# Maxima of two wide banks taken in two VectorE operations, each bank's mask behind its own

### What does this kernel compute?

```python
x = x + attn_a(layernorm(x))   # softmax(mask(scores)) @ V, scores from Q, W_cross and shifted K; causal
x = x + ffn(layernorm(x))      # 8 experts, top 2, gelu
x = x + attn_b(layernorm(x))   # softmax(q @ k.T * scale + sliding_mask) @ V, window 128
x = x + ffn(layernorm(x))
# both attentions, per batch and head:
scores = jnp.where(causal, q @ k.T * scale, -inf)
attn = jax.nn.softmax(scores, axis=-1)
out = jnp.einsum('bhqk,bkhd->bqhd', attn, V)
```

### Which lines change?

The wide maximum becomes two operations, one for each bank, and each counts in `a.max`; a round therefore counts 3 instead of 2, and every wait on `a.max` is renumbered. The mask of bank 1 waits for the first of the two operations and the mask of bank 2 for the second.

```diff
--- before.py
+++ after.py
@@ -1001,9 +1001,10 @@
                                             AX.X, ALU.max, negate=True).then_inc(a.max, 1)
 
                 def wide_max(n, u):
-                    pairs = ps_scores[1][:, 1:3, :].rearrange("p a (j k) -> p (a j) k", j=2)
-                    nc.vector.tensor_reduce(negmax[:, 1, u, :], pairs, AX.X, ALU.max, negate=True
-                                            ).then_inc(a.max, 1)
+                    for half in range(2):
+                        pairs = ps_scores[1][:, 1 + half, :].rearrange("p (j k) -> p j k", j=2)
+                        nc.vector.tensor_reduce(negmax[:, 1, u, 2 * half:2 * half + 2], pairs, AX.X, ALU.max,
+                                                negate=True).then_inc(a.max, 1)
 
                 def row_max(n, u):
                     near_max(n, u)
@@ -1020,7 +1021,7 @@
                                             ).then_inc(a.qk_split, 1)
 
                 def split_negmax(n):
-                    dve.wait_ge(a.max, 8 * n + 8)
+                    dve.wait_ge(a.max, 12 * n + 12)
                     nc.vector.tensor_copy(negmax_hi[:], negmax[:]).then_inc(a.neg_step, 1)
                     dve.wait_ge(a.neg_step, n + 1)
                     nc.vector.tensor_copy(negmax2[:, :, :, 0, :], negmax_hi[:].bitcast(F32))
@@ -1279,15 +1280,15 @@
 
 
                     if slot == 0 and live(b + 1):
-                        pe.wait_ge(a.max, 8 * b + 13)
+                        pe.wait_ge(a.max, 12 * b + 19)
                     if slot == 1 and live(b + 1):
-                        pe.wait_ge(a.max, 8 * b + 15)
+                        pe.wait_ge(a.max, 12 * b + 22)
                     if slot == 2 and live(b + 2):
-                        pe.wait_ge(a.max, 8 * b + 17)
+                        pe.wait_ge(a.max, 12 * b + 25)
                     elif slot == 2 and live(b + 1):
-                        pe.wait_ge(a.max, 8 * b + 15)
+                        pe.wait_ge(a.max, 12 * b + 22)
                     if slot == 3 and live(b + 2):
-                        pe.wait_ge(a.max, 8 * b + 19)
+                        pe.wait_ge(a.max, 12 * b + 28)
                     bank_0_read(b, slot)
 
                 def bank_0_read(b, slot):
@@ -1379,10 +1380,12 @@
                     mm(ps[:, 0, :].rearrange("p (j c) -> p j c", j=G), ident_bf[:],
                        diagonal.unsqueeze(1).to_broadcast([P, G, P]), start=True, stop=False, skip_group_check=True)
 
-                def mask_wide(ps, diagonal, both, side):
+                def mask_wide(ps, diagonal, both, side, read=None):
 
 
                     for bank in (1, 2):
+                        if read is not None:
+                            pe.wait_ge(a.max, read - 2 + bank)
                         pairs = ps[:, bank, :].rearrange("p (j c) -> p j c", j=2)
                         if a.window:
                             mm(pairs, ident_bf[:],
@@ -1401,9 +1404,8 @@
                     if live(n):
                         if r == 0:
                             pe.wait_ge(a.stack, 4 * n + 4)
-                        if r or later(n):
-                            pe.wait_ge(a.max, 8 * n + 2 * r)
-                        mask_wide(maxima, causal[:], window, 1)
+                        read = 12 * n + 3 * r
+                        mask_wide(maxima, causal[:], window, 1, read if r or later(n) else None)
                     if live(b):
                         if u == 0:
                             pe.wait_ge(a.negmax_rows, 16 * HG * (b + 1))
```

### What did one profiled run look like?

How to read it: one execution, slowest core, us unless ns; L and a number is a source line. 1 busy time by engine, 2 the same in 40 slices (tenths; PEclk the granted TensorE clock), 3 DMA queues, 4 the chain that set the end, 5 groups by cost and what they waited for, 6 DMA issues and landing times.

```text
span 2182.6 us, 53910 instructions
## 1 busy us (share of the span) xinstructions
PE 1856.9 (85%) x18888; PEld 1396.9 (64%) x18888; DVE 1667.2 (76%) x4757; ACT 1180.4 (54%) x2094; POOL 819.2 (38%) x863
## 2 busy tenths in 40 slices
PE   2899999999983999999169999999999649999990
PEld 1555555555543999999135555555555449999990
DVE  4578889898865777777646888888888767777772
ACT  1466666666632666666026666566666336666650
POOL 0002222322233666666500122222222446666554
PEclk9799999999975999999659999999999869999995
DMA  3000000000004676767500000000000056667658
GB/s 108 3 3 18 18 18 18 18 19 18 18 21 134 230 232 233 230 225 232 164 1 3 8 18 18 18 17 16 16 18 18 23 172 229 229 235 231 227 190 236
DMA packets 127732, 212.07 MB, mean 97 GB/s; under 512 B 16456, under 2 KB 97994, under 8 KB 127178
## 3 DMA queue, kind: packets, MB, share of 16 engines
q1 hardware_dynamic: 109898, 172.74, 24.8%
q0 software_dynamic: 17408, 35.95, 4.9%
q10 hardware_dynamic: 256, 1.07, 0.2%
HBM read 167.49 MB, written 42.24 MB: 96 GB/s over the span
## 4 chain that ended last, share of the span: by engine, by line
DVE 31%; issue 25%; PE 22%; POOL 17%; DMA 2%; ACT 1%; SPq 1%; POOLq 0%; DVEq 0%; ACTq 0%
DVE negmax L1005 12%; POOL y_by_token L591 11%; PE ps_scores L1388 5%; DVE negmax L1000 5%; POOL probs L586 4%; PE ps_scores L1379 4%; PE ps_scores L1424 3%; PE ps_scores L1432 2%; PE ps_scores L1392 2%; DVE negmax L1026 2%; DVE stats L1061 1%; POOL x_by_slot L548 1%; DMA w<-y_by_token 1%; PE ps_work L1351 1%; DVE rden L1035 1%
## 5 line engine op out<-in xcount | busy, mean ns | idle before, releaser
L667 ACT ACTIVATE probs<-ps_scores 128x1536 f32<-128x1536 f32 x256 | 371.2, 1450 | 61.8 <-PE ps_scores L1436 61.7
L591 POOL DMA_INDIRECT y_by_token<-probs,y_row x288 | 338.9, 1177 | 164.6 <-POOL probs L586 117.2
L631 ACT ACTIVATE gelu<-ps_scores,w 128x256 f32<-128x256 f32 x576 | 242.0, 471 | 246.3 <-PE ps_scores L1225 245.2
L884 DVE SCALAR_TENSOR_TENSOR probs<-ps_scores,w,gelu 128x256 f32<-128x256 f32 x576 | 252.4, 480 | 155.0 <-ACT gelu L631 154.8
L1223 PE MATMUL ps_scores<-moe_hi 128*128 128x256 f32 x1152 | 351.0, 305 | 4.0 <-DVE moe_lo L907 4.0
L548 POOL DMA_INDIRECT x_by_slot<-rows,slot_now x256 | 251.1, 981 | 252.6 <-DVE rows L1144 184.9
L1225 PE MATMUL ps_scores<-moe_hi,moe_lo 128*128 128x256 f32 x1152 | 326.7, 284 | 0.0
L1224 PE MATMUL ps_scores<-moe_lo,moe_hi 128*128 128x256 f32 x1152 | 326.5, 283 | 0.0
L1005 DVE TENSOR_REDUCE negmax<-ps_scores 128x4 f32<-128x1024 f32 x256 | 311.0, 1215 | 0.0
L1234 PE MATMUL ps_scores<-w,probs 128*128 128x128 f32 x2304 | 304.4, 275 | 2.0 <-DVE probs L884 2.0
L1000 DVE TENSOR_REDUCE negmax<-ps_scores 128x4 f32<-128x512 f32 x256 | 176.5, 690 | 164.4 <-PE ps_scores L1432 163.6
(11 more groups left out here) (213 smaller groups left out, 4414.5 us busy)
## 6 DMA issues: line engine op xcount, KB each, us to landing
w<-in_experts SPq DMA_DIRECT2D x144, 836.0 KB, 4.3
x_slots<-x_by_slot SPq DMA_DIRECT2D x144, 130.0 KB, 4.3
w<-y_by_token SPq DMA_DIRECT2D x64, 256.0 KB, 4.0
y_by_token<-probs,y_row POOLq DMA_INDIRECT x288, 3.1
qk_stack<-negmaxT SPq DMA_DIRECT2D x256, 8.0 KB
x_by_slot<-rows,slot_now POOLq DMA_INDIRECT x256, 2.4
out<-x SPq DMA_DIRECT2D x4, 1024.0 KB, 9.2
x_by_slot<-in_no_rows ACTq DMA_DIRECT2D x8, 130.0 KB, 3.8
```

The costliest lines, as they stand in the source:

```text
L591: pool.indirect_dma_start(out=y_by_token, in_=y[:, par, s_, :], in_offset=None, out_offset=bass.IndirectOffsetOnAxis(ap=y_row[:, par, s_:s ...
L631: last = nc.scalar.activation(gelu[:, c, :], ps_gate(c), ACT.Gelu, bias=w[:, par, B_GATE + c:B_GATE + c + 1])
L667: nc.scalar.activation(probs[:, u % 2, :], scores, ACT.Exp).then_inc(a.exp, 1)
L884: last = nc.vector.scalar_tensor_tensor(hid[:, par % 2, c, :], ps_up(c), w[:, par, B_UP + c:B_UP + c + 1], gelu[:, c, :], ALU.add, ALU.mult)
```

### How long did it take before?

| what | value |
|---|---|
| median of three runs | 2183.78 us (2182.62 to 2190.3) |
| profiled execution | 2184.42 us, span 2182.6 us |
| busy in the span: PE / DVE / ACT / POOL | 85% / 76% / 54% / 38% |
| busy in 400 to 600 us (first attention): PE / DVE | 182.91 / 178.03 us of 200 us |
| busy in 1250 to 1700 us (second attention): PE / DVE | 423.22 / 389.00 us of 450 us |
| granted clock in both stretches | 1.00 |
| share of the chain that ended last: DVE L1005 / DVE L1000 | 12% / 5% |
| the chain of one batch, first attention (404.74 to 422.62 us) | L1005 four times, twice followed by the masks of L1392 |
| the chain of one batch, second attention (1408.53 to 1422.77 us) | L1005 four times, three times followed by the masks of L1388 |

### What was expected?

The prediction took the handover of maxima banks between VectorE and TensorE in both attention stages to bound the kernel. Over 32 batches each, 2 us lost and 5 us gained make about 3 us gained: 2180 us, range 2166 to 2198 us.

### What happened to the run time?

Faster: a run takes 0.56% less time than it did.

The changed kernel takes 2174.57 us (median of five runs, 2172.66 to 2175.86) against 2184.68 us of the kernel before in the same comparison: a ratio of 0.9944 with a 95% interval of 0.9928 to 0.996, or 10.1 us less. The profiled execution has a span of 2172.7 us (2182.6 before).

The account below looks back on a forecast made before the run.

Parts of the forecast that it names:

- the likeliest case: Whole kernel: a time within 0.5% of the kernel before, chance 0.57; slower by over 0.5% had 0.18.
- the price of the second operation: Both attention stages: splitting the wide maximum adds 0.07 us a round, 18 us if every round paid it.
- the return in the two rounds of the second attention that were counted: Second attention: one 0.22 us mask runs inside TensorE's wait, returning 2 x (0.22 - 0.07) us a batch.
- the first round of the second attention: Second attention: one of three passes from VectorE to the mask, with VectorE as busy by itself, not counted as returning.
- the fourth round, in both stages: Both attention stages: a round where the batch stays on VectorE, charged 0.07 us with no return.
- the first attention: First attention: 2 x (0.11 - 0.07) - 2 x 0.07 = -0.06 us a batch, 2 us lost over 32 batches.
- the count of two returning rounds: First attention: a batch goes from VectorE to the mask in two rounds of four, and stays on VectorE in the others.
- the count of the rounds that pay: Both attention stages: two rounds of four in each batch pay 0.07 us without any return.

### Why was the prediction right in its range and low in its gain?

The forecast was 2180 us, a gain of about 3 us, with the likeliest case within 0.5%. Measured are 2174.57 us and a ratio of 0.9944: inside the range of 2166 to 2198 us, on the forecast side of no change, but three times the gain, and just beyond 0.5%, a case to which the forecast gave a chance of 0.25.

In what follows, a batch is read by the distances from the start of one wide maximum to that of the next. A batch has four, called intervals 1 to 4. The early mask is the mask of bank 1, which no longer waits for the maxima of bank 2.

**The main cause.** In the second attention the mask of a wide bank fills 512 columns and takes 0.22 us on TensorE. The first bank's mask now runs while VectorE is still taking the maxima of the second bank, in a wait in which TensorE was idle. With the change put into the second attention alone the kernel took 2173.98 us, all of the gain. With both masks held back behind the second operation it took 2193.62 us, where the change takes 2174.57 us and the kernel before 2184.7 us. The early mask is thus worth some 19 us, and the second operation costs some 9 us of it. A longer mask confirms its place: with the mask of bank 1 written twice in the second attention, a batch of that stage grew by 0.64 us in the kernel before (18.72 to 19.36 us) and by 0.31 us in the changed one (18.35 to 18.66 us).

**Right: the price of the second operation, where it is paid.** It was put at 0.07 us, from maxima that start 0.60 us apart though each lasts 0.68 us, and not at the 165 ns of two separate operations. Two operations last 1.28 us against 1.22 us, and with both masks behind the second operation three of the four intervals of a batch of the second attention grew by 0.06 us each.

**Right: the return in the two rounds of the second attention that were counted.** It was put at 0.22 - 0.07 = 0.15 us each. Intervals 2 and 3 went from 4.14 to 3.99 us and from 4.07 to 3.91 us, 0.15 and 0.16 us. That the early mask doesn't hold VectorE up is seen in the two maxima, which last 1.28 us together with the mask of the first bank written beside the second of them, and also with both masks behind them. The Trainium skill, "PSUM — Partial Sum Buffer", section "PSUM bank collisions raise a hardware error", says that TensorE and VectorE run clean on different banks and collide on the same partitions of one; this kernel keeps each bank's mask behind its own reader, and no run here shows a collision.

**Wrong: the first round of the second attention.** The prediction saw three rounds that pass from VectorE to the mask, took VectorE to be as busy by itself in one of them and charged it 0.07 us. That must be interval 1, as of the three it is the one in which VectorE has the most other work. It gained 0.07 us (4.79 to 4.72 us). VectorE was not the limit, TensorE was, by about a tenth of a microsecond. These are VectorE's rows before the near maximum of that interval (L1000), in the timeline of the kernel before:

```profile
1411.78 0.17 DVE L1090 TENSOR_TENSOR z<-lc,z_max 128x16 f32<-128x16 f32 x1
1411.98 0.69 DVE L1000 TENSOR_REDUCE negmax<-ps_scores 128x4 f32<-128x512 f32 x1
```

and in that of the changed kernel:

```profile
1405.95 0.17 DVE L1091 TENSOR_TENSOR z<-lc,z_max 128x16 f32<-128x16 f32 x1
1406.04 0.68 DVE L1000 TENSOR_REDUCE negmax<-ps_scores 128x4 f32<-128x512 f32 x1
```

The near maximum came 0.20 us after the small operation ahead of it, and comes 0.09 us after it now. The wait of 0.11 us was hidden under the length of the small operation, and no idle time is printed on the row. With both masks behind the second operation this interval took 4.85 us, so the early mask gives it 0.13 us, until VectorE's own work is the limit.

**Wrong: the fourth round, in both stages.** It was charged 0.07 us and paid nothing: in the second attention interval 4 took 5.73 us before and after, and also with both masks behind the second operation. VectorE's copy of the split maxima there (L1026 before, L1027 now) ends when a GpSimd addition ends. The timeline of the kernel before, first attention:

```profile
434.14 0.69 DVE L1000 TENSOR_REDUCE negmax<-ps_scores 128x4 f32<-128x512 f32 x1 [0.28 <-PE ps_scores L1432]
...
436.13 0.72 POOL L561 TENSOR_TENSOR x<-x,y_att 128x256 f32<-128x256 f32 x1 [4.72 <-ACT y_att L722]
436.21 0.68 DVE L1026 COPY negmax<-negmax_hi 128x32 f32<-128x32 f32 x1
```

and of the changed kernel:

```profile
435.86 0.69 DVE L1000 TENSOR_REDUCE negmax<-ps_scores 128x4 f32<-128x512 f32 x1 [0.22 <-PE ps_scores L1434]
...
437.85 0.72 POOL L561 TENSOR_TENSOR x<-x,y_att 128x256 f32<-128x256 f32 x1 [4.68 <-ACT y_att L722]
437.99 0.62 DVE L1027 COPY negmax<-negmax_hi 128x32 f32<-128x32 f32 x1
```

The copy starts 2.07 us after the near maximum before and 2.13 us after it now, and ends 2.75 us after it in both, 0.04 us behind the GpSimd operation. The 0.06 us come out of a wait that looks like a long copy. The second attention has the same: the operation behind the copy starts 2.06 us after the wide maximum in the median of both kernels, though the copy starts 0.07 us later now. This reading of the cause rests on the traces; no run moved the GpSimd operation.

**Nearly right: the first attention.** It was to lose 0.06 us a batch and lost nothing: 17.88 us before and after, and with the change there alone a ratio of 0.9988 (0.9972 to 1.0004). The four intervals of one batch are 4.67, 3.71, 3.75 and 5.76 us before, and 4.73, 3.66, 3.76 and 5.74 us after. The first pays 0.06 us and the second gets back 0.05 us, close to the 0.07 and 0.04 us of the forecast. In the first VectorE is indeed the limit: the near maximum comes 0.09 us after the small operation ahead of it in both kernels, in the median. The third gets nothing, which the count of two returning rounds missed; the fourth pays nothing, for the reason above. In the third the early mask meets another wait. Before:

```profile
431.00 1.21 DVE L1005 TENSOR_REDUCE negmax<-ps_scores 128x4 f32<-128x1024 f32 x1
...
433.03 0.10 PEld L1379 LDWEIGHTS ps_scores<-causal,ident_bf 128*128 128x128 bf16 x1 [0.32 <-ACT qk_stack L689]
```

After:

```profile
432.71 1.28 DVE L1006 TENSOR_REDUCE negmax<-ps_scores 128x2 f32<-128x512 f32 x2
...
434.75 0.10 PEld L1380 LDWEIGHTS ps_scores<-causal,ident_bf 128*128 128x128 bf16 x1 [0.35 <-ACT qk_stack L689]
```

The mask of bank 0 waits for ScalarE's copy out of that bank, and comes 2.03 and 2.04 us after the wide maximum. With both wide masks behind the second operation it comes at 2.03 us too, in the median, and the interval stays at 3.75 us.

**The sum.** The forecast for the second attention was 2 x (0.22 - 0.07) - 2 x 0.07 = 0.16 us a batch. The intervals give 0.15 + 0.16 + 0.07 + 0.00 = 0.38 us (18.73 to 18.35 us), or 12 us if all 32 batches had it. Measured from first to last exponential of that stage are 9.6 us, and 10.7 us with the change there alone, as its first and last batches run otherwise. The step that failed is the count of the rounds that pay: two were charged in each stage, and in the second none was left that lost.

### What carries over to other kernels?

Where one engine releases several banks with one operation and the next engine has a separate piece of work for each bank, splitting can pay only if the piece that goes ahead is longer than what the second operation adds: here 0.22 us against 0.06 us. It is not enough: in the other stage it was 0.11 us against 0.06 us, and nothing came of it, as one round was bound by VectorE and another by the next wait. Read the room as the time between the waiting engine's arrival and the release. With the freed mask written twice, 0.44 us, a round with 0.31 us of room grew by 0.13 us, though TensorE's row there still showed 0.20 us of idle time. Before a round is booked as bound by one engine, measure the start distances of its operations, as a wait shorter than the operation ahead shows no idle time on the row.

### What did the runs show of the hardware?

- A maximum over 512 columns of a PSUM bank lasts 0.68 us, and the next starts 0.60 us after it started. Splitting one of 1024 columns cost 0.06 us and not the 2 x 0.69 - 1.22 = 0.16 us of the single durations.
- A VectorE copy of 128x32 took 0.18 us alone, but 0.58 to 0.68 us beside a GpSimd addition of mostly 0.72 us. Of the 64 such copies in the trace before, and of the 64 after, 58 ended 0.03 to 0.05 us behind that addition, and the six without one beside them took 0.18 us. The Trainium skill, "SBUF — State Buffer", section "Who interferes with whom", says that VectorE's copies can take a port pair that is shared with GpSimd as an exclusive lock, and that the later one of the two is blocked until the first has finished. The trace agrees: in its two batches shown above the copy starts 0.08 and 0.14 us after the addition, and ends 0.04 us behind it.
- The granted clock at the end of the first attention (600 to 640 us) was 0.70 in one profiled execution and 0.96 in another, and the last four batches there took 66.9 and 60.3 us. Low and high values occur without the change there: with the change in the second attention alone they were 0.70 and 67.1 us, and that kernel was as fast as the full change, 2173.98 us; in the kernel before with one mask written twice in the second attention they were 0.87 and 61.9 us.
